# A convolution pipeline whose loop over the 30 middle images is written out on every engine

**Profile.** One profiled execution on the slowest core, in us unless ns is written; L12 is line 12 of the kernel. 1 busy time (PEld: TensorE's weight loads), 2 busy tenths in 40 slices (PEclk: granted clock), 3 DMA queues, 4 the chain that ended last, 5 costly groups with the idle time before them and its releaser, 6 DMA issues.

```text
span 5519.8 us, 113584 instructions
## 1 busy us (share of the span) xinstructions
PE 5285.7 (96%) x41744; PEld 1726.6 (31%) x41744; DVE 2165.8 (39%) x3208; ACT 3499.4 (63%) x4226; POOL 3225.6 (58%) x1540
## 2 busy tenths in 40 slices
PE   4999999999999999999999999999999999999999
PEld 1333333333333333333333333333333333333332
DVE  2434333343333343333433334333343333343344
ACT  3666666666666666666666666666666666666666
POOL 6666555565556665556555566556565655665562
PEclk9999999999999999999999999999999999999999
DMA  8767666676666766666766667666676666767674
GB/s 167 172 157 171 162 161 154 164 170 161 154 163 157 165 163 163 157 159 164 167 158 156 162 158 171 155 164 157 163 165 162 158 161 161 165 159 162 162 167 102
DMA packets 456016, 886.07 MB, mean 161 GB/s; under 512 B 53608, under 2 KB 315944, under 8 KB 447272
## 3 DMA queue, kind: packets, MB, share of 16 engines
q1 hardware_dynamic: 455592, 879.25, 67.6%
HBM read 476.35 MB, written 134.25 MB: 111 GB/s over the span
## 4 chain that ended last, share of the span: by engine, by line
PE 96%; issue 3%; DMA 1%; ACT 0%; POOL 0%; SPq 0%; DVE 0%; ACTq 0%; POOLq 0%
PE ps_hid L443 36%; PE ps_c L465 35%; PE ps_delta L457 16%; PE ps_mask L465 8%; DMA perc<-in_xk 1%; ACT hid L302 0%; DMA xs<-in_xs 0%; ACT oskew L322 0%; POOL pair L256 0%; SPq L198 0%; POOL pair L274 0%; POOL smooth L259 0%; POOL feat L266 0%; POOL feat L281 0%; POOL smooth L278 0%
## 5 line engine op out<-in xcount | busy, mean ns | idle before, releaser
L302 ACT ACTIVATE hid<-ps_hid,bias 128x1024 f32<-128x1024 f32 x2048 | 2172.4, 1110 | 1609.3 <-PE ps_hid L443 1609.2
L443 PE MATMUL ps_hid<-perc,wa 48*128 48x512 f32 x8192 | 2090.6, 630 | 222.9 <-issue 156.9
L266 POOL TENSOR_TENSOR feat<-smooth 128x1024 f32<-128x1024 f32 x256 | 532.5, 2080 | 1963.9 <-DMA perc<-feat 1963.5
L393 DVE SCALAR_TENSOR_TENSOR skew<-ps_mask,x 64x512 f32<-64x512 f32 (+2 forms) x1152 | 715.7, 630 | 1992.7 <-PE ps_mask L465 1985.6
L443 PEld LDWEIGHTS ps_hid<-perc,wa 48*128 48x128 f32 x8192 | 720.4, 190 | 1587.1 <-issue 1213.0
L465 PE MATMUL ps_c<-o,g 128*32 128x512 f32 (+2 forms) x4352 | 1016.3, 591 | 4.7 <-ACT oskew L322 4.7
L465 PE MATMUL ps_c<-oskew,g 128*32 128x512 f32 (+2 forms) x4360 | 1016.6, 591 | 0.5 <-ACT oskew L322 0.5
L457 PE MATMUL ps_delta<-hid,w 128*32 128x512 f32 x8192 | 981.0, 593 | 3.2 <-ACT hid L302 3.2
L465 PE MATMUL ps_c<-skew,g 128*32 128x512 f32 (+2 forms) x4360 | 979.5, 572 | 0.0
L465 PE MATMUL ps_c<-x,g 128*32 128x512 f32 x4096 | 978.4, 598 | 0.0
L415 DVE SCALAR_TENSOR_TENSOR y<-ps_c,bias,skew 128x512 f32<-128x512 f32 x513 | 384.7, 750 | 1242.6 <-PE ps_c L465 1242.6
(11 more groups left out here) (19 smaller groups left out, 2149.8 us busy)
## 6 DMA issues: line engine op xcount, KB each, us to landing
perc<-feat SPq DMA_DIRECT2D x2048, 128.0 KB, 5.4
xs<-in_xs SPq DMA_DIRECT2D x256, 774.0 KB, 4.3
perc<-in_xk SPq DMA_DIRECT2D x512, 256.0 KB, 5.7
x<-in_xl SPq DMA_DIRECT2D x256, 512.0 KB, 7.1
out<-y SPq DMA_DIRECT2D x256, 512.0 KB, 7.5
hid<-in_ru SPq DMA_DIRECT2D x1, 4096.0 KB
g<-in_g SPq DMA_DIRECT2D x1, 448.0 KB, 4.5
y<-in_mk SPq DMA_DIRECT2D x1, 256.0 KB, 4.7
```

Of the source, the lines that this page charges most:

```text
L266: pool.tensor_tensor(by_parity(b, 0), columns(smooth[:, :, 2:WP]), columns(smooth[:, :, 0:W]), ALU.subtract).then_inc(s_sx, 1)
L302: nc.scalar.activation(hid[:, q % 2, 4 * half:4 * half + 4, 2 * two * WH:2 * (two + 1) * WH] .rearrange("p g (t w) -> p t g w", t=2), ps_h ...
L393: return dve.scalar_tensor_tensor(out=dst, in0=count[lanes, first:last], scalar=0.0, in1=ring(x, here + first, last - first, XRING * TP, l ...
L443: last = nc.tensor.matmul(ps_hid[m % 2][:, n, :], wa[at:at + KROWS, :], perc[at:at + KROWS, slot, two, N * half:N * half + N], start=True, ...
```

**Old kernel.**

| | before |
|---|---|
| time, median of 3 | 5522.14 us (5520.23 to 5522.95) |
| the profiled execution's own time | 5521.61 us |
| its span | 5519.8 us |
| instructions | 113584 |
| PE busy | 5285.7 us (96%), 41744 products |
| PEld busy | 1726.6 us (31%) |
| DVE busy | 2165.8 us (39%) |
| ACT busy | 3499.4 us (63%) |
| POOL busy | 3225.6 us (58%) |
| mean granted TensorE clock | 0.981 |
| DMA, mean rate | 161 GB/s |

**Computes.**

```python
# layer 0
p = concat([sobel_x(x), sobel_y(x), x])            # 48 channels, 3x3 depthwise
h = relu(W1 @ p + b1)                              # 128 channels
x = x + (W2 @ h + b2) * (rand_u < 0.5)             # 16 channels
alive = maxpool3x3(x[:, 3]) > 0.1
x = x * alive
# layer 1
o = relu(conv3x3(x, w1) + b1)
out = conv3x3(o, w2) + b2 + x
```

**Change tried.** On the four computing engines (in `walk`) and on SyncE, the hardware loop becomes a Python loop. Each of the 30 images is emitted as code of its own, `i` is an integer in all of it, every wait is on a constant, every DRAM address is a constant, and `gated` emits the wait alone.

```diff
             for s in range(-6, STEPS):
                 step(0, s)
-            with eng.Fori(1, B - 1) as i:
+            for i in range(1, B - 1):
                 for j in range(STEPS):
                     step(i, j)
             for j in range(STEPS + LAG_C2 + 4):
...
             sp.wait_ge(s_zero, 1)
             for s in range(-2, STEPS):
                 step(0, s)
-            with sp.Fori(1, B - 1) as i:
+            for i in range(1, B - 1):
                 for j in range(STEPS):
                     step(i, j)
             for j in range(STEPS + LAG_C2 + 4):
```

**Outcome.** The kernel now needs 4.5% less time.

The kernel takes 5273.59 us (median of 4 runs, 5273.07 to 5274.89) where the kernel before takes 5521.18 us in the runs beside it: a ratio of 0.9553, with a 95% interval of 0.9537 to 0.957. It is faster by 247.6 us.

The account below looks back on a forecast made before the run. TensorE was taken to bound the kernel. Idle time of 156.9 us plus 29 x 3.39 us gives 255 us, from 5522 to 5267; with 3 us for small waits the forecast was 5270 us, 8 in 10 between 5256 and 5300.

Parts of the forecast that it names:

- the larger term: At the loop's edge on TensorE: 29 idle stretches before a pass's first product, put down to issue, 156.9 us in all.
- the term for the clock: After each TensorE return the granted clock is 0.52 for 7.1 us, slowing the first products: 3.39 us lost per return.
- the return that was read: TensorE's return after the pass ending at 2090.4, where the first eight products take 3.79 us, the next sixteen 3.38.
- Small waits that the edges had absorbed: Allowance on the forecast time for small waits hidden at the loop's edges until now: 3 us added.
- Register and branch work vanishes: In the loop: this work goes away, but TensorE's wait for it showed nowhere except at the returns; no size given.
- The written-out code should need no more fetching: Code fetch: 6.70 MB is fetched already, passes seemingly anew each time, so written-out code should need no more.
- the rival of code that arrives late: Never-repeated code arrives late, say twice more per image at about 8.8 us each, ending near 5790 us; slower: chance 0.03.
- the 59 bytes: Fetched code of 6.70 MB per each of 113,584 instructions, taken as a sign that passes are fetched anew.
- The other engines and the DMA keep their slack: VectorE, ScalarE, GpSimd and the DMA (share 0.68 in a pass) keep their slack at a pass of 162 us.

**Why the prediction was right.**

The prediction gave 5270 us, 5256 to 5300, and faster with a chance of 0.95. The measured time is 5273.59 us, down from 5521.18 us. The direction, the mechanism and the larger term held; the term for the clock was sized too large, and two smaller differences hid part of that.

**The main cause.** What the change removes is TensorE's 29 returns to the head of its loop, at each of which it stood idle, 5.41 us on average, with one 16 KB packet of code arriving meanwhile. With a prefetch hint for the loop's branch added on TensorE alone, and every loop, branch and computed wait kept, the kernel took 5275.30 us, as fast as the written-out one to 1.7 us. With TensorE's loop alone written out it took 5275.95 us; with everything written out except TensorE's loop, 5543.85 us, no gain at all. With two images in a pass, and so 14 returns, it took 5388.75 us: 8.1 us more per return than with none.

**"29 idle stretches, 156.9 us in all, put down to issue and not to a semaphore."** This was read correctly. The trace before names no engine for them, and none was at fault: with TensorE's loop alone written out they are gone. All of the 156.9 us went. The trace before also shows code arriving while TensorE stands: in each of the 29 stretches exactly one packet of 16 KB, which ends 1.7 to 2.1 us before TensorE goes on. In the 4.6 us from 2090.4 to 2095 the view of the DMA queues has it so (packets, MB, share):

```profile
q8 instruction: 1, 0.02, 2.1%
```

**"A return costs more than the idle time: 3.39 us lost at the lower clock."** The mechanism was right. At the return that was read, TensorE stands idle for 4.6 us, the granted clock then reads 0.52 for 7.1 us, and the first eight products take about twice as long (3.79 us against 1.92); without the idle stretch it stays at 1.00. The size was off: busy time fell by 89.0 us, 3.07 us per return and not 3.39. The step that failed is taking one return for all. In other returns of the kernel before, the clock was back at 1.00 sooner, 4.4 and 5.7 us after the first product began in the two below against 6.8 us in the one that was read, and the same sixteen convolution products took less than the 3.38 us of the return that was read (chain of waits, start us, us, what, two returns):

```profile
390.69 3.78 PE ps_hid L443 x8
394.48 2.19 PE ps_c L465 x16
...
730.75 3.78 PE ps_hid L443 x8
734.53 2.82 PE ps_c L465 x16
```

Measured against 1.86 us at the full clock, the second group loses 0.33 and 0.96 us here where the return that was read loses 1.52. Over all 29 returns its loss runs from 0.33 to 1.72 us, 1.22 on average, while that of the eight before them hardly varies, 1.6 to 1.8 us (both by the starts of the products). The term is 9 us too large out of 98.

**"Small waits that the edges had absorbed: 3 us."** They did not appear. TensorE's waits other than the first one are 10.7 us before and after alike, in the lists of TensorE's waits. That the sum missed by only 3.6 us is partly luck. The clock term was 9 us too large; this allowance happened to take back 3 us of it, and 2.5 us more came from small differences between executions and in the first wait: from the 5522 us of the sum to the measured median is 248.4 us, where the two terms make 245.9 in the profiled executions.

**"Register and branch work vanishes, but TensorE's wait for it showed nowhere but at the returns."** It held more strictly than it was put: with the hint, that work remains, at the returns as well, and the time is within 1.7 us of the written-out kernel's, so a return's 8.5 us is not made of it.

**"The written-out code should need no more fetching", and the rival of code that arrives late, 5790 us.** Code that is executed once was fetched in time: TensorE was busy for 162.40 of 162.40 us in the stretch shown, none of its waits is put down to issue, and code moved was 6.64 MB against 6.82 MB. The evidence for this stood in the trace before, where written-out code and the inside of each pass ran without such a stretch. The reason given, that passes were fetched anew each time, holds for TensorE only: from one return to the next q8 has 13 packets in every pass. The queue it was read from follows TensorE's loop: 5.54 MB with that loop written out, alone or with the others, and 6.70 MB with only the others written out. So the 59 bytes, a division of this queue by the instructions of all engines, mean little. The second queue of code moved 0.12 MB before and 1.10 MB after. In the kernel before it has no packet from 331 to 5344 us: the code on it was not fetched anew with each pass. The total stayed even because the first queue lost slightly more than the second one gained.

**"The other engines and the DMA keep their slack."** The pass became shorter by the whole return, the DMA share rose from 0.68 to 0.72, and no new wait of TensorE appeared.

**What to carry to other kernels.**

Idle time put down to issue that came once per pass, before the first instruction of the loop's body, was here the loop's return on that engine. On TensorE, which bounds this kernel, it was worth its idle time plus the slower products that followed: 8.5 us a pass. The returns of the other four engines, which have slack, cost at most 2.4 us in all once TensorE had none. Before a loop is written out, try announcing its branch ahead: on the one engine that matters it gave the same time, 5275.30 against 5273.59 us, with the loop kept.

**What the runs showed of the hardware that was not expected.**

- On TensorE's queue of code, the written-out loop moves less than the loop. There were 409 packets of 16 KB before, 338 with TensorE alone written out, and 381 with the hint: 71/29 = 2.4 packets more per return than straight code without the hint, and 43/29 = 1.5 with it. What those packets held was not read from the trace, nor how many of them go back to the 1921 instructions that the kernel before executes beyond those of the kernel with TensorE alone written out.
- In these runs the idle stretch did not go by how busy the DMA engines were. It took 5.41 us on average in the kernel before, at a DMA share of 1.06 to 1.10 where it was read; 4.61 us at 0.75 to 0.80, with the loads of x and the stores of the output cut to an eighth; and 6.61 us at 0.91 to 1.03, with every engine but TensorE written out. What differs is when the one packet of code in the stretch begins: 2.3, 1.6 and 3.7 us after TensorE stopped, on average. The packet itself took 1.1 to 1.2 us in all three, and TensorE went on 1.8 to 1.9 us after its end. What delays the packet's start is not known from these runs.
- The code on the second queue was not fetched anew with each pass of one image, but seems to have been with a pass of two. That queue moved 0.12 MB in the kernel before, none of it from 331 to 5344 us, 1.10 MB with everything written out, and 2.12 MB with two images in a pass. Which engines' code it is was not read.
